# Statistics of the last quarter ahead of weight copies, and a signal after each four transposes

### What does this kernel compute?

```python
def _L0_tok_ref(x, scale):          # x: (32, 256) token ids
    ...
    p_e = jnp.take_along_axis(p_sorted, jnp.clip(k_e, 0, S - 1), axis=1)
    p_o = jnp.take_along_axis(p_sorted, jnp.clip(k_o, 0, S - 1), axis=1)
    sin_part = jnp.where(ev[..., None], jnp.sin(p_e[..., None] / dim_t), 0.0)
    cos_part = jnp.where(od[..., None], jnp.cos(p_o[..., None] / dim_t), 0.0)
    return jnp.concatenate([sin_part, cos_part], axis=-1)

def _layernorm(x, axis=-1, eps=1e-05):
    m = jnp.mean(x, axis=axis, keepdims=True)
    v = jnp.var(x, axis=axis, keepdims=True)
    return (x - m) / jnp.sqrt(v + eps)
...
h = _L0_tok_ref(x, L0_tok_scale)
h = h + _L0_attn_ref(_layernorm(h, axis=-1), ...)
h = h + _L0_ffn_ref(_layernorm(h, axis=-1), ...)
```

### What was edited?

VectorE's program calls `stats(3)` directly behind `reduce(3)`, ahead of the scaling of the slots and of the copies of weights, which follow it. TensorE signals after every four transposes instead of after eight, and ScalarE waits for one signal before each of its two copies instead of for one before both.

```diff
@@ -241,7 +241,8 @@
             for b in range(CB):
                 ins = tr(bank[5 + b // 4][:, (b % 4) * P:(b % 4 + 1) * P],
                          et[:, c * CB + b, :, :].rearrange("p r u -> p (r u)"), ident)
-            ins.then_inc(s_tr, 1)
+                if b % 4 == 3:
+                    ins.then_inc(s_tr, 1)
 
@@ -372,6 +373,7 @@
         stats(2)
         reduce(3)
+        stats(3)
         dve.wait_ge(s_pw, 1)
         v.tensor_scalar(phn[:, :], sl[:, :], r1[:, 2:3], None, ALU.mult).then_inc(s_phn, 1)
@@ -385,7 +387,6 @@
         v.tensor_copy(wv[:, :], bank[0][:, 0:D])
-        stats(3)
         dve.wait_ge(s_wf, 2)
@@ -414,8 +415,8 @@
         def turned(c):
-            act.wait_ge(s_tr, c + 1)
             for h in range(2):
+                act.wait_ge(s_tr, 2 * c + h + 1)
                 ins = f(eT[:, c * CB + 4 * h:c * CB + 4 * h + 4, :].rearrange("p b n -> p (b n)"), bank[5 + h], ACT.Copy)
             ins.then_inc(s_eT, 1)
```

### What did one profiled run look like?

The page is one execution under the profiler, slowest core; times in us unless marked ns, Lnnn a source line. Parts: engine busy times, 40 slices in busy tenths (PEclk is TensorE's granted clock), DMA queues, the critical chain, the costliest instruction groups (busy, mean ns, idle before and its releaser), DMA issues. The chain is left out here.

```text
span 1436.3 us, 27471 instructions
## 1 busy us (share of the span) xinstructions
PE 1294.1 (90%) x9624; PEld 1072.2 (75%) x9624; DVE 928.6 (65%) x1848; ACT 741.6 (52%) x1552; POOL 501.6 (35%) x431
## 2 busy tenths in 40 slices
PE   4399999999788877899999999999999999998878
PEld 2266666666455566788889898898888888887776
DVE  7728988888868867557557556565566476562216
ACT  5366666666268854635544635546455455453200
POOL 2613555555532232333332422423323323321100
PEclk9999999999899999999999999999999999999968
DMA  2000000000035560433624526326236336236868
GB/s 46 0 2 24 24 24 24 24 21 15 23 107 165 167 188 15 126 88 87 187 70 134 155 75 168 111 73 189 80 86 187 87 84 186 85 102 206 242 259 324
DMA packets 154664, 152.90 MB, mean 106 GB/s; under 512 B 26960, under 2 KB 147056, under 8 KB 154576
## 3 DMA queue, kind: packets, MB, share of 16 engines
q1 hardware_dynamic: 150224, 145.45, 34.4%
q10 hardware_dynamic: 4352, 6.29, 1.2%
HBM read 95.07 MB, written 41.94 MB: 95 GB/s over the span
## 5 line engine op out<-in xcount | busy, mean ns | idle before, releaser
L2005 POOL TENSOR_TENSOR x_w1l<-x_w1r,x_w1h 128x1024 fp32r<-128x1024 f32 x64 | 152.6, 2385 | 247.8 <-ACT x_w1h L1880 247.8
L1951 ACT ACTIVATE x_gl<-pair,x_b1T 128x512 f32<-128x512 f32 x128 | 88.0, 687 | 237.4 <-PE pair L1624 237.3
L1804 DVE SCALAR_TENSOR_TENSOR x_av<-pair,x_b1T,x_gl 128x512 f32<-128x512 f32 x128 | 95.9, 750 | 154.3 <-ACT x_gl L1951 153.7
L1640 PE MATMUL pair<-x_w2r,x_av 128*128 128x192 f32 x1024 | 178.6, 328 | 6.9 <-DVE x_av L1804 6.3
L1640 PEld LDWEIGHTS pair<-x_w2r,x_av 128*128 128x128 f32 x1024 | 167.5, 191 | 9.6 <-DVE x_av L1804 8.0
L1620 PE MATMUL pair<-x_sAh,x_w1h 128*128 128x512 f32 x256 | 111.4, 435 | 10.0 <-POOL x_w1l L2005 7.3
L1621 PE MATMUL pair<-x_sAl,x_w1h 128*128 128x512 f32 x256 | 101.5, 397 | 0.0
L1622 PE MATMUL pair<-x_sAh,x_w1l 128*128 128x512 f32 x256 | 101.2, 395 | 0.0
L1623 PE MATMUL pair<-x_sB,x_w1h 128*128 128x512 f32 x256 | 101.2, 395 | 0.0
L1624 PE MATMUL pair<-x_sB,x_w1l 128*128 128x512 f32 x256 | 100.8, 394 | 0.0
L869 DVE RECIPROCAL a_rden<-a_den 128x256 f32<-128x256 f32 (+1 forms) x32 | 81.5, 2547 | 3.5 <-ACT a_den L1022 3.1
(11 more groups left out here) (247 smaller groups left out, 3167.8 us busy)
## 6 DMA issues: line engine op xcount, KB each, us to landing
x_w1r<-in_L_ffn_w SPq DMA_DIRECT2D x64, 256.0 KB, 3.2
x_w1r<-in_L_ffn_w SPq DMA_DIRECT2D x128, 128.0 KB, 3.0
yn_d<-a_qp SPq DMA_DIRECT2D x16, 768.0 KB, 3.4
x_w2r<-in_L_ffn_w SPq DMA_DIRECT2D x32, 384.0 KB, 3.3
x_oS<-x_os SPq DMA_DIRECT2D x128, 96.0 KB, 2.2
c_o2b<-o_d SPq DMA_DIRECT2D x16, 768.0 KB, 15.6
arena<-yn_d SPq DMA_DIRECT2D x14, 768.0 KB, 7.6
h_d<-a_h SPq DMA_DIRECT2D x16, 384.0 KB, 2.4
```

What stands on the lines that cost most here:

```text
L1640: ins = mm(out, av[:, (NHC * e + h) % (NHC + 2), cols], w2r[e % 2][:, h, :], start=h == 0, stop=h == NHC - 1)
L1804: v.scalar_tensor_tensor(av[:, n % (NHC + 2), :], bank[n % 2][:, :], b1T[:, c:c + 1], gl[n % 2][:, :], ALU.add, ALU.mult).then_inc(u_act, 1)
L1951: f_(gl[n % 2][:, :], bank[2 + n % 2][:, :], ACT.Gelu_apprx_tanh, bias=b1T[:, c:c + 1]).then_inc(u_gl, 1)
L2005: p.tensor_tensor(w1l[j % 2][:, :, :, :].rearrange("p a c n -> p (a c n)"), w1r[j % 2][:, :, :, :].rearrange("p a c n -> p (a c n)"), w1h[ ...
```

### What were the times without the change?

| | |
|---|---|
| Time, median of 3 runs | 1438.63 us (1437.96 to 1438.88) |
| Time of the profiled execution | 1438.45 us |
| Span of the profiled execution | 1436.3 us |
| Granted TensorE clock, mean | 0.975 |
| TensorE matmul busy | 1294.1 us (90%) |
| VectorE busy | 928.6 us (65%) |
| ScalarE busy | 741.6 us (52%) |
| GpSimd busy | 501.6 us (35%) |
| Encoding ends (last ScalarE copy) | about 72.0 us into the span |

### Faster or slower?

Change in run time: -0.23%.

| | before | after |
|---|---|---|
| Time, median of 8 runs each | 1438.2 us (1435.86 to 1438.88) | 1434.32 us (1430.94 to 1435.96) |
| Ratio after to before | | 0.9977 (95%: 0.9967 to 0.9986) |
| Time of the profiled execution | 1438.45 us | 1430.94 us |
| Span of the profiled execution | 1436.3 us | 1428.8 us |
| Granted TensorE clock, mean | 0.975 | 0.977 |

The profiled execution of after is the fastest of its eight, so the 7.5 us between the two spans is twice the 3.9 us between the medians. What the change did has to be read at its place, and the rest has to be asked for separately.

The account below looks back on a forecast made before the run. The last quarter's encoding was taken as one chain across the engines with nothing beside it, before the attention. Statistics 1.9 us plus signal 0.5 make 2.4: 1438.63 - 2.4 = 1436.2 us, range 1435.0 to 1437.6.

Parts of the forecast that it names:

- within 0.2%: Whole kernel's time: chance 0.76 of staying within 0.2%, against 0.20 for faster and 0.04 for slower by over 0.2%.
- The statistics were to start: Last quarter's encoding: statistics near 59.55 us instead of 61.56, power near 62.25 instead of 64.27, 2.0 us earlier.
- this term: First part, last quarter's statistics moved ahead: 2.0 us earlier, power perhaps 0.2 longer beside busy VectorE, counted as 1.9 us.
- The scaling and the copies: VectorE, last quarter: some 2.2 us of work runs beside the power, ends near 65.7 us, costs nothing.
- The signal after four transposes: Second part, ScalarE's copies: half of 1.09 us stays behind the last quarter's transposes, 0.5 us gained; other quarters pass nothing on.
- The reason given: Other three quarters: transposes gain the same, but the next work waits for VectorE, which is busy throughout.
- The way to slower: Nine moved copies each held up beside GpSimd's work: VectorE ends near 76 us, time 1442.6 us; slower by over 0.2%: 0.04.
- the sum: Seam between encoding and attention: 1.9 + 0.5 = 2.4 us, which should move everything behind the attention's first matmul.

### Why the prediction came out as it did

The prediction was 1436.2 us with a range of 1435.0 to 1437.6; the time was 1434.32 us against 1438.2 for the kernel before, and the forecast that it would most likely stay within 0.2% missed a ratio of 0.9977 (0.9967 to 0.9986).

The main cause of the measured gain is the one foretold. The attention's first matmul starts at 69.87 us instead of 72.36, in both profiles of the changed kernel, 2.49 us earlier where 2.4 were forecast. With the statistics alone moved, the way from the last sine to that matmul was 2.02 us shorter; with the new signal alone, the matmul started 0.49 us earlier. The clock has no part in these 2.49 us: the last eight transposes took 1.97 us and the attention's first eight matmuls 2.08 us before and after. The times agree as far as they resolve it: 1435.28 us with the statistics alone moved (ratio 0.9989, 0.9980 to 0.9997) and 1437.3 us with the signal alone (1.0005, 0.9993 to 1.0016), against 1436.5 for the kernel before.

Point by point:

- The statistics were to start at 59.55 us and the power at 62.25; they started at 59.54 and 62.27. The power was given 0.2 us more beside a busy VectorE and took 2.90 us as before, so this term was 2.0 and not 1.9.
- The scaling and the copies moved behind the statistics were to end near 65.7 us, ahead of the transposes. They ended at 64.97, the transposes began at 66.96.
- The signal after four transposes was to give 0.5 us in the last quarter and nothing in the other three. It gave 0.49, and with it alone VectorE's count behind the first quarter still started at 40.41 us. The reason given, that VectorE is busy throughout, does not hold there: it stood idle for 2.54 us ahead of that count and waited for TensorE, whose order puts the next matmuls behind all eight transposes.
- The way to slower, copies held up beside GpSimd's work, did not come. The nine copies took 1.83 us (1.81 before), and the scaling fell from 1.52 to 0.31.

The step that failed is the last one: that the sum "should move everything behind it", so that 1438.63 - 2.4 is the time, with a range of 1.2 to 1.4 us to either side. It gave nothing to the length of what stands behind the seam, which varies from execution to execution. Two things are wrong with it. First, the 1438.63 us were a median of three runs within 1 us of one another, taken for the kernel's time. In a later comparison 35 runs of the same kernel lay between 1433.34 and 1441.94 us, with a median of 1436.5, so this kernel's own spread is wider than the whole range. Second, the lead won at the seam between encoding and attention does not arrive at the end unchanged. In the first profile of the changed kernel it was 3.2 us up to 385 us, 2.6 at 1300 us and 7.1 at the combining stage. The last 4.5 of these arose in a stretch of 80.2 us (75.7 in the changed kernel) with the same work on every engine, in which TensorE's granted clock was 0.91 before and 0.97 after. The changed kernel run a second time needed 78.6 us for it at a clock of 0.93, and the kernel before run a second time 79.9 us at 0.91; with the statistics alone moved it took 80.0 us. So 2.9 of those 4.5 us came and went between two executions of the same changed kernel, and the rest is not shown to belong to the change.

The forecast of 1436.2 us was 1.9 us above the time. Of this, 0.4 us lie in its start (the kernel before took 1438.2 us over the eight runs of that comparison, not 1438.63), 0.1 us in the sum (2.49 for 2.4), and 1.4 us in the gain, which was 3.9 us and not the 2.5 by which the attention began earlier. That last part did not come again: the same two kernels compared a second time gave 1434.8 against 1436.5 us, a gain of 1.7 us, ratio 0.9987 (0.9978 to 0.9996) after 0.9977 (0.9967 to 0.9986). The two intervals overlap between 0.9978 and 0.9986, which is 2.0 to 3.2 us of 1437, and the 2.5 us at the seam lie in it. That the excess over them is chance is what the second comparison suggests; the runs don't prove it. Nor do they show why the kernel before took 1438.2 us in one comparison and 1436.5 in the other.

One part stays open. Behind the attention's start the changed kernel's lead grew from 2.49 to 3.2 us in the first profile and to 3.0 in the second, within 12 us. The reason is TensorE's clock, which rose sooner:

```profile
78.79 1.92 PE L619 MATMUL pair<-arena 64*128 64x256 f32 x8
80.49 1.62 PE L642 MATMUL pair<-rfs,a_fs 64*128 64x128 f32 x16
81.95 1.10 PE L628 MATMUL pair<-a_fs,rfs 64*128 64x512 f32 x4
```

```profile
76.30 1.19 PE L620 MATMUL pair<-arena 64*128 64x256 f32 x8
77.57 1.16 PE L643 MATMUL pair<-rfs,a_fs 64*128 64x128 f32 x16
78.71 1.13 PE L629 MATMUL pair<-a_fs,rfs 64*128 64x512 f32 x4
```

The first three lines are of the kernel before, the others of the changed one. From the attention's second group of eight 64x256 matmuls to the 64x512 ones two groups later, the kernel before took 3.16 us (78.79 to 81.95) and the changed one 2.41 (76.30 to 78.71) and, run again, 2.62. In both profiles of the kernel before the clock rose 9.0 to 9.3 us after the attention's start, in the five profiles of the four altered kernels (the change, either part of it, the extra matmuls) 6.8 to 7.7 us after it. The Trainium skill, in "TensorE: Matmul & The Clock Gate", section "What's actually happening", says that the gate's window is "free-running" and does not start with the kernel, so that the same kernel measures different counts of slow matmuls. By that rule the 0.5 to 0.7 us can be chance. The middle and late stretches, which differed between two executions of one kernel, agree with it; the rise near 80 us, later in two profiles out of two of before than in five out of five of the others, rather speaks against it: chance alone would put just these two last in one case of 21. So a share of up to 0.7 us that belongs to the change is neither shown nor excluded. Either would leave the main cause as it is.

### What carries over to other kernels?

Where one chain of small steps crosses the engines at a seam, look for the engine that does unrelated work between two of its links, and move that work behind the link: here 2.0 us for one moved line, as the rows before had it. A signal in the middle of a group of transposes pays only where the copies behind it end the chain, as in the last of four quarters here. And before a range is set for a change of a few microseconds, ask for the spread of the kernel itself: three runs agreed within 1 us where 35 spread over 8.6.

### What did the runs show of the hardware?

- The printed granted clock can be wrong ahead of an execution's first clock record. For the first profile of the kernel before and the second, the stretch from 72 to 82 us reads:

```profile
72.00:82.00 10.00, 8.44 (x46) 6.27 (x46) 1.61 (x2) 5.39 (x6) 6.91 (x21) 1.00 0.01 2
```

```profile
72.00:82.00 10.00, 8.79 (x46) 6.32 (x48) 1.61 (x2) 5.68 (x6) 6.90 (x21) 0.55 0.01 2
```

  It says 1.00 and 0.55, yet in both the attention's first eight matmuls took 2.08 us, and the same eight took 1.03 us a little later, when the clock had risen. The durations are to be trusted there, not the column. The mean of a whole execution shares the fault: 0.975 and 0.957 for these two profiles of one kernel, whose spans are 1436.3 and 1436.0 us.
- TensorE's clock at the seam had a price of its own: twelve extra matmuls whose result nothing reads (24 in the trace), in a gap of 5.9 us, shortened the next eight transposes from 1.97 to 1.09 us and brought the attention's start forward by 0.83 us, though they add work and move nothing. The kernel took 1434.97 us, a ratio of 0.9986 (0.9976 to 0.9995). The clock was back at its half level by 71.5 us, 1.4 us after the transposes' end, after waits of 2.42 and 1.43 us.
- In a stretch of about 78 us near the end of the experts, with the same work on every engine, the length went with the mean granted clock over seven profiles: 75.7 us at 0.97, 77.1 at 0.96, 78.4 and 78.6 at 0.93, 79.9 to 80.2 at 0.91.
